# Keys' inverse roots on GpSimd, queries straight behind the keys, raw weights through SyncE, sums of cells in two halves

### What is the reference?

```python
k = jnp.einsum('btd,od->bto', x, Wk)...        # 2048 tokens, 4 groups of 64
v = jnp.einsum('btd,od->bto', x, Wv)...
q = _rms(q, q_norm_scale); k = _rms(k, k_norm_scale)   # x * rsqrt(mean(x*x) + EPS) * (1 + scale)
q = _rope(q, pos); k = _rope(k, pos)
k_blocks = k_blocks.at[blk, :, off, :].set(...)        # new keys into the paged pool
k_all = k_blocks[block_tables]...                      # and gathered back, as v_all
p = softmax(where(allowed, q k_all * SCALE, -inf)); o = p v_all
...
deltas = softmax(expert_atom_weights) @ atoms          # 8 experts x 4096 cells
weighted = deltas * sigmoid(importance)
contrib = segment_sum(xg * vals, rows)                 # cells can repeat: their sums are needed
out = xt @ W.T + contrib
```

### What was edited?

The inverse roots of the keys are made on GpSimd, by the bit trick and three Newton steps that the queries already used there; each of the 14 small instructions waits for the one before by a semaphore and not by a drain. ScalarE's `Sqrt` and VectorE's part are gone, and the squares run a pair of tiles ahead of the scaling. TensorE makes both query tiles back to back, the second in bank 2, ahead of the raw products. SyncE loads the raw weights where GpSimd did. The first batch's key transposes use banks 3 and 4. The cell sums come in two halves of 32 matmuls.

```diff
 # SyncE
             load_x(3)
+            sp.dma_start(gate0[:], ...); sp.dma_start(gate1[:], ...)
+            sp.dma_start(raw_wo, ...); sp.dma_start(raw_w1, ...); sp.dma_start(raw_b, ...)
             (atoms, load_q(0), mask_bc)
...
-            sp.wait_ge(S["bk"], uses(-1)["p1"] + 1)
+            sp.wait_ge(S["o_p1"], 1)
             load_q(1)
 # GpSimd
-            po.dma_start(...)                        # the five raw loads
+            def step(ins):
+                n = next(root_steps)
+                ins.then_inc(S["step"], 1)
+                po.wait_ge(S["step"], n)
+            def inverse_roots(src, out, k):
+                x, y, t = nw_x[:, 0:k], nw_y[:, 0:k], nw_t[:, 0:k]
+                step(po.tensor_scalar(x, src, 1.0 / HD, RMS_EPS, ALU.mult, ALU.add))
+                step(po.tensor_scalar(y.bitcast(I32), x.bitcast(I32), -0.5, 1597463007.0, ALU.mult, ALU.add))
+                for n in range(3):
+                    step(po.tensor_tensor(t, y, y, ALU.mult))
+                    step(po.tensor_tensor(t, t, x, ALU.mult))
+                    step(po.tensor_scalar(t, t, -0.5, 1.5, ALU.mult, ALU.add))
+                    if n < 2:
+                        step(po.tensor_tensor(y, y, t, ALU.mult))
+                return po.tensor_tensor(out, y, t, ALU.mult)
+            def key_roots(n):
+                r = slice(2 * (n % 2), 2 * (n % 2) + 2)
+                po.wait_ge(S["kv_sq"], 2 * n + 2)
+                wait(po, S["kv_nr"], 2 * n - 2)
+                inverse_roots(ss[:, r]..., rstd[:, r]..., 2 * NG).then_inc(S["rst"], 2)
...
+            for n in range(NT // 2):
+                key_roots(n)
             po.wait_ge(S["idx_ok"], 1)
             old_rows(0)
 # TensorE, opening
             project_q(opening, 0)
+            pe.wait_ge(S["kv_nr"], NT - 5)
+            queries(1, 2).then_inc(S["o_p1"], 1)
             pe.wait_ge(S["raw_dma"], 16 * 5)
             (raw products)
-            project_q(opening, 1)
-            (cell deltas)
             turn_q(opening, 0)
+            cell_deltas()
             pe.wait_ge(S2["kvd"][0], 64)
             for p in range(2):
-                turn_k(opening, p, 0)
-            pe.wait_ge(S["wgt_ok"], 1)
-            pe.wait_ge(S["att_w"], 16 * (2 * KC + 1))
+                turn_k4(ps[:, 3 + p, :], 0, p).then_inc(S["o_k"], 1)
 # TensorE, period 0 (att_w is waited for in period 1)
-                    if j == 5 and first:
-                        cell_sums(at)
+                    if j in (3, 5) and first:
+                        cell_sums(at, (j - 3) // 2)
 # ScalarE
-            def roots(n, xs):                        # Sqrt of the reciprocal
-            for n in range(NT // 2 - 1): squares x2; roots; scaled x2    (the last pair one by one)
+            squares(0), squares(1)
+            for n in range(NT // 2):
+                for t in (2 * n + 2, 2 * n + 3):
+                    if t < NT:
+                        squares(t)
+                for t in (2 * n, 2 * n + 1):
+                    scaled(t)
...
             squares_q(opening, 0)
+            ac.wait_ge(S["o_p1"], 1)
+            squares_of(1, 2)
             (copies of the raw products)
-            squares_q(opening, 1)
 # VectorE
-            def sums_k(n, first, xs):                # 6 small instructions and 5 drains for a pair
-            sums_k(0, 0, BOTH)
-            for n in range(NT // 2 - 1): index slice, sums_k(n + 1), rope_k x2
+            for n in range(NT // 2):
+                for x in range(2):
+                    rope_k(2 * n + x)
+                if n in (0, 1, 2, 3, 4): next(index)
+                if n in (2, 4):          next(index)
+                if n == 5: tables(0, tabq_a, tabq_b)
+                if n == 6: sparse_eq(0, 4)
...
             rope_q(0)
-            sparse_eq(0, 8)
             rope_q(1)
             outside(0); build_mask(0)
+            sparse_eq(4, 8)
             cell_weights()
```

More of the change, by code:

```diff
@@ L1 @@
+import itertools
 import numpy as np
@@ L104, in program @@
         wkv = words(R2, 0, [KC, D])
-        mark_w = words(R2, 5632, [2])
         tabk_a = words(R2, 5888, [NT, HD])
         tabk_b = words(R2, 6912, [NT, HD])
-        imp = words(R2, 7936, [ST, NE])
+        imp = words(R2, 5632, [ST, NE])
         wgt = words(R2, 15872, [ST, NE + 1])
@@ L117, in program @@
         nrm = [words(R2, 14336 + KD * s, [KD]) for s in range(2)]
-        sq = [words(R2, 14848 + KD * s, [KD]) for s in range(2)]
+        sq = [words(R2, base, [KD]) for base in (14848, 15104, 5120, 5376)]
         sin_t = words(R2, 15360, [NT, HD // 2])
@@ L206, in program @@
         tot = sb("tot", [P, ST, NE])
-        ss = sb("ss", [P, 2, NG])
-        rstd = sb("rstd", [P, 2, NG])
-        root = sb("root", [P, 2, NG])
+        ss = sb("ss", [P, 4, NG])
+        rstd = sb("rstd", [P, 4, NG])
         ssq = sb("ssq", [P, 16])
@@ L219, in program @@
         junk_a = sb("junk_a", [P, 4])
+        mark_w = junk_a[:, 2:4]
         lg = sb("lg", [P, 2, NE])
@@ L269, in program @@
                      "delta wgt_ok eqa cell_ok pre_w pre_c b1_p zdone r_end zrows mscat bk bc e_in e_lg e_row "
-                     "s_dot s_mx s_exp s_sc s_pt s_pe s_pv s_ot m_done att_w kv_mm kv_sq kv_nr rec rst root ssd p1r p1o q_ss q_nw q_rp xq "
+                     "s_dot s_mx s_exp s_sc s_pt s_pe s_pv s_ot m_done att_w kv_mm kv_sq kv_nr rst step p1r p1o o_p1 o_k o_kc q_ss q_nw q_rp xq "
                      "r_sel r_slot r_ok l_f l_ex l_mt k_mt r_l r_lexp acc_z xs_sc x2_sc w5 w1_ok b1_d b2_d fc1_d fc2_d c_rt c_rtc").split():
@@ L283, in wait @@
                 eng.wait_ge(semaphore, value)
-        USES = {"open": ("p0", "p1", "q0", "k0", "k1"),
[1 row of a table removed]
+        USES = {"open": ("p0", "q0"),
[1 row of a table added]
                 "mid": ("a0", "q1", "h0", "p0", "a1", "p1", "h1", "q0", "k0", "k1", "rt"),
@@ L347, in _ @@
             load_x(3)
+            sp.dma_start(gate0[:], d["gate0_t"].rearrange(chunked, p=P)).then_inc(S["raw_dma"], 16)
+            sp.dma_start(gate1[:], d["gate1"].rearrange(chunked, p=P)).then_inc(S["raw_dma"], 16)
+            sp.dma_start(raw_wo, d["wo"].rearrange(chunked, p=P)).then_inc(S["raw_dma"], 16)
+            sp.dma_start(raw_w1, d["w1"].rearrange(chunked, p=P)).then_inc(S["raw_dma"], 16)
+            sp.dma_start(raw_b, d["b_o"].rearrange(chunked, p=P)).then_inc(S["raw_dma"], 16)
             for x in range(2):
@@ L501, in _ @@
             chunked = "(k p) n -> p k n"
[L502 to L509, removed]
+            root_steps = itertools.count(1)
+            def step(ins):
[15 more added lines that the diff above has]
+                r = slice(2 * (n % 2), 2 * (n % 2) + 2)
+                flat = "p a b -> p (a b)"
+                po.wait_ge(S["kv_sq"], 2 * n + 2)
+                wait(po, S["kv_nr"], 2 * n - 2)
+                inverse_roots(ss[:, r].rearrange(flat), rstd[:, r].rearrange(flat), 2 * NG).then_inc(S["rst"], 2)
             def old_rows(b):
@@ L530, in scales @@
                 po.wait_ge(S["q_ss"], 2 * b + 2)
[L531 to L545, removed]
+                step(inverse_roots(ssq[:], nw_y[:], 16))
+                po.tensor_scalar(q_scale[:, b % 2, :], nw_y[:], -SCALE, None, ALU.mult).then_inc(S["q_nw"], 1)
             def over_rows(b):
@@ L680, in turn_k4, with queries @@
                 return m
+            def queries(t, b):
+                pe.wait_ge(S["xq"], 16 * (t // 2) + 16)
+                return chunks(ps[:, b, :], lambda k: xq[:, k, t % 2 * P:(t % 2 + 1) * P], lambda k: wq[:, k, :])
             def project_q(at, t):
-                pe.wait_ge(S["xq"], 16 * (t // 2) + 16)
                 wait(pe, bc, at[f"p{t % 2}"])
-                chunks(ps[:, 0, :], lambda k: xq[:, k, t % 2 * P:(t % 2 + 1) * P], lambda k: wq[:, k, :]).then_inc(bk, 1)
+                queries(t, 0).then_inc(bk, 1)
             def turn_q(at, t):
@@ L735, in project, with cell_deltas, cell_sums @@
                 half(x, 0).then_inc(bk, 1)
-            def cell_sums(at):
-                pe.wait_ge(S["wgt_ok"], 1)
+            at_v = atoms.rearrange("a (p t) -> a t p", t=ST)
+            def cell_deltas():
+                pe.wait_ge(S["pre_c"], 1)
+                pe.wait_ge(S["atoms_d"], 32)
+                pe.wait_ge(S["kv_nr"], NT)
+                for t in range(ST):
+                    for y in range(2):
+                        m = pe.matmul(ps[64 * y:64 * y + 64, 6 + y, t * NE:(t + 1) * NE], at_v[64 * y:64 * y + 64, t, :],
+                                      eaw_t[64 * y:64 * y + 64, :], start=True, stop=True)
+                m.then_inc(S["delta"], 1)
+            def cell_sums(at, x):
                 pe.wait_ge(S["eqa"], ST // 4)
-                wait(pe, bc, at["ct"])
-                for t in range(ST):
-                    m = pe.matmul(ps[:, 0, t * (NE + 1):(t + 1) * (NE + 1)], eq_all[:, t, :], wgt[:, t, :], start=True, stop=True)
+                pe.wait_ge(bc, at[f"ct{x}"])
```

(92 more changed lines are left out.)

### Where does the old version spend its time?

The page is one execution under the profiler, slowest core; times in us unless marked ns, Lnnn a source line. Parts: engine busy times, 40 slices in busy tenths (PEclk is TensorE's granted clock), DMA queues, the critical chain, the costliest instruction groups (busy, mean ns, idle before and its releaser), DMA issues.

```text
span 1098.0 us, 18432 instructions
## 1 busy us (share of the span) xinstructions
PE 939.5 (86%) x4690; PEld 608.3 (55%) x4691; DVE 557.5 (51%) x2242; ACT 419.0 (38%) x1283; POOL 329.3 (30%) x368
## 2 busy tenths in 40 slices
PE   6995899889999887509889997998299999999994
PEld 2463465555555444304335446887277777777772
DVE  4678657776767888443334441555323333333331
ACT  3452445655665555101111111221155444455540
POOL 3003215656753440302334430224112222121221
PEclk9986789999999999759999998999599999999998
DMA  8947323343334443258787755993733333423430
GB/s 282 313 192 239 110 59 78 99 127 92 99 93 154 147 135 123 95 173 251 204 206 142 128 88 177 354 370 126 225 74 69 62 58 71 75 58 70 77 45 0
DMA packets 76552, 152.12 MB, mean 139 GB/s; under 512 B 15719, under 2 KB 24599, under 8 KB 74832
## 3 DMA queue, kind: packets, MB, share of 16 engines
q1 hardware_dynamic: 38624, 84.87, 23.8%
q0 software_dynamic: 25520, 45.11, 19.9%
q10 hardware_dynamic: 12352, 21.51, 6.0%
HBM read 94.05 MB, written 69.00 MB: 148 GB/s over the span
## 4 chain that ended last, share of the span: by engine, by line
PE 57%; DVE 17%; DMA 9%; issue 8%; ACT 4%; DVEq 3%; SPq 1%; POOL 0%; ACTq 0%; POOLq 0%
PE ps L657 45%; DMA acc<-R,tok_i 5%; PE ps L663 4%; PE ps L723 2%; DVE R L1516 2%; DVE R L1534 2%; DVE R L1505 2%; PE ps L711 1%; DMA R<-rows 1%; ACT R L1011 1%; DMA rows<-zrow 1%; DMA new_kv<-R 1%; PE ps L704 1%; ACT R L968 1%; PE ps L743 1%
## 5 line engine op out<-in xcount | busy, mean ns | idle before, releaser
L657 PE MATMUL ps<-R 128*128 128x128 f32 (+4 forms) x2768 | 685.4, 404 | 28.9 <-DVE R L1400 13.0
L657 PEld LDWEIGHTS ps<-R 128*128 128x128 f32 x2768 | 420.7, 195 | 253.7 <-issue 238.4
L629 POOL DMA_INDIRECT out_x<-R,tok_i x39 | 60.4, 1548 | 253.0 <-DVEq L1859 157.2
L663 PE MATMUL ps<-ident,R 128*128 128x128 f32 x440 | 67.5, 286 | 74.9 <-DMA R<-rows 59.3
L663 PEld LDWEIGHTS ps<-ident,R 128*128 128x128 f32 x440 | 53.7, 147 | 108.7 <-issue 94.1
L1022 ACT ACTIVATE R<-R,nmx 128x384 f32<-128x384 f32 x128 | 78.3, 621 | 79.0 <-DVE nmx L1505 78.9
L558 POOL DMA_INDIRECT rows<-R,slot_i x64 | 65.1, 1018 | 140.9 <-ACT lg L1136 61.2
L629 POOL DMA_INDIRECT acc<-R,tok_i x39 | 60.5, 1551 | 133.8 <-DVE R L1768 130.0
L1505 DVE CUSTOM_DVE_ANT_0 R<-ps,R,q_scale 128x384 f32<-128x384 f32 x128 | 73.7, 613 | 34.3 <-issue 34.3
L711 PE MATMUL ps<-ident,R 128*128 128x128 f32 x384 | 57.7, 286 | 27.7 <-DVE R L1516 17.2
L1181 ACT ACT_TABLE_LOAD x18 | 23.1, 1283 | 148.2 <-PE ps L657 148.2
(11 more groups left out here) (292 smaller groups left out, 900.4 us busy)
## 6 DMA issues: line engine op xcount, KB each, us to landing
R<-rows SPq DMA_DIRECT2D x78, 258.0 KB, 3.3
R<-in_fc ACTq DMA_DIRECT2D x16, 1024.0 KB, 7.4
m_buf<-R SPq DMA_DIRECT2D x8, 1024.0 KB, 6.7
R<-m_buf SPq DMA_DIRECT2D x16, 512.0 KB, 4.8
R<-acc SPq DMA_DIRECT2D x32, 256.0 KB, 6.1
R<-in_x_t SPq DMA_DIRECT2D x4, 1024.0 KB, 9.8
R<-in_x_t SPq DMA_DIRECT2D x8, 512.0 KB, 3.4
new_kv<-R SPq DMA_DIRECT2D x16, 256.0 KB, 2.0
```

The costliest lines, as they stand in the source:

```text
L629: po.indirect_dma_start(out=sums[s], out_offset=bass.IndirectOffsetOnAxis(ap=tok_i[:, s:s + 1], axis=0), in_=y_sb[s], in_offset=None, boun ...
L657: m = pe.matmul(out, lhs(k), rhs(k), start=(k == 0 and first), stop=(k == KC - 1 and last))
L663: m = pe.transpose(out[:, k * P:(k + 1) * P], src[:, k * P:(k + 1) * P], ident[:])
```

### How fast was the old version?

| what | value |
|---|---|
| median of 3 runs | 1097.27 us (1095.62 to 1097.56) |
| the profiled execution's own time | 1099.74 us |
| its span in the profile | 1098.0 us |
| TensorE (PE) busy | 939.5 us, 86% |
| VectorE (DVE) busy | 557.5 us, 51% |
| ScalarE (ACT) busy | 419.0 us, 38% |
| GpSimd (POOL) busy | 329.3 us, 30% |
| mean granted TensorE clock | 0.935 |

### What happened to the run time?

New time over old: 0.9891, so faster.

The changed kernel takes 1086.05 us (median of four, 1082.06 to 1088.24), the kernel before 1097.41 us (1095.62 to 1099.34). The ratio is 0.9891, with a 95% interval of 0.9867 to 0.9914: 11.4 us faster.

A forecast was written before the change was run, and what follows sets the result against it. TensorE was taken to bound the opening: 74.5, raw products to 85.6, cell deltas to 94, transposes to 97 instead of 113.5; 1 to 2 us from the clock, queueing against it. Gain 15.5, forecast 1081.8 us, 8 in 10 between 1075 and 1091.

The forecast's parts named there:

- The gain of 15.5 us: Whole kernel: likeliest saving, from the earlier first score tile passed on by the periods, less possible DMA queueing.
- the keys should end near 80 us: Key loop before the first score tile: with roots on GpSimd, keys end near 80 us, about 10 earlier.
- a few us: Opening: DMA queueing of stores behind the raw loads, sharing one queue, can cost a few us.
- GpSimd's price, 5 to 6 us a pair: Key roots: fourteen small GpSimd instructions take 5 to 6 us a pair, under TensorE's 6.9, overlapped with ScalarE.
- The way to a slower kernel: Key roots: 0.65 us an instruction, 9 us a pair, keys end near 97, kernel about 1103 us; slower 0.04.
- TensorE's sum (97 us): Opening on TensorE: keys and queries until 74.5, raw products 85.6, cell deltas 94, key transposes 97; first score tile there.
- the 12.55 us of idle time ahead of the second query tile: TensorE after the raw products, kernel before: idles 12.55 us until VectorE has rotated the first query tile.
- Another 1 to 2 us: Opening on TensorE: 1 to 2 us more return because the clock no longer falls there.
- within 1 us: Cell sums: splitting them moves the same matmuls and is worth within 1 us.
- the periods pass the shift on: Periods behind the first score tile: they are TensorE's and should pass its earlier start on.

### Why was the prediction right, and where its sum was off?

**Main cause.** The keys' inverse roots on GpSimd, with ScalarE's squares a pair of tiles ahead, made the kernel faster. With this part alone in the kernel before it took 1083.65 us against 1097.76 on the same chip; with this part alone taken out of the changed kernel it took 1099.09 us against 1098.29, so nothing was left (some 3 us of that run's loss are its own: it put cell comparisons ahead of the first query rotation). Whether the third engine or the squares ahead gave more is not shown, since every run moved both. The loop over the keys went round between VectorE and ScalarE every 7.0 us, as long as TensorE needs for a pair, so the lag from its start never closed. With GpSimd in the middle and the squares a pair ahead, a pair took 5.35 us (32.1 us for six), and the last key was rotated at 84.92 us instead of 89.94.

**The direction and the range were right.** 1081.8 us was forecast, with 1075 to 1091; 1086.05 was measured. The gain of 15.5 us was put 4.1 us too high: the first score tile came 10.6 us sooner, at 102.86 us, not 16.5 at 97.

**The step that failed: "the keys should end near 80 us".** They ended at 84.92. Some 4 of the missing 4.9 us come from one wait: ScalarE may go on with the fifth tile only when the first store of keys has landed, and that was at 52.8 us instead of 48.4. The raw loads, moved to SyncE, stood behind its wait for the fourth key tile and were issued at 27.1 us instead of 20.1; from 20 to 27 us the DMA engines were busy for 0.47 instead of 1.02, and the store queued behind landed later. All nine traces part in this way: in the five kernels whose raw loads were issued from 19 or 20 us on, the share was 0.97 to 1.02 and ScalarE went on at 46.4 to 48.7 us; in the four that issued them behind the wait it was 0.43 to 0.50, and ScalarE went on at 52.8 to 55.6. The prediction allowed "a few us" because the stores would share one queue with the loads. The size was near, the mechanism was another: with the loads still in SyncE's queue, but issued ahead of that wait, ScalarE went on at 46.4 us, the last key was rotated at 81.5 and the kernel took 1078.5 us. The Trainium skill, DMA: Bandwidth & Descriptors, section Issuing engines are not separate DMA queues, says that copies from all issuing engines run on the same 16 DMA engines and that a second issuer saves only the time of issue. The runs agree: the same bytes in the stores' own queue delayed ScalarE no longer (46.4 us) once they were issued in time. With the loads on GpSimd, as before the change, the last key came at 80.75 us.

**GpSimd's price, 5 to 6 us a pair, was a little low for very unequal pairs.** The prediction's own numbers, fourteen instructions of 0.30 us with 0.15 idle before each, make 6.3 us. Measured were 3.95 us with VectorE idle, 8.41 us for the last pair, and 6.1 us on average over the last four. With the cell comparisons moved away from that pair it took 7.04 us, and the two instructions that had met them 0.20 us each instead of 0.99 and 0.80. The way to a slower kernel that the prediction named, 0.65 us for an instruction with its semaphore, was approached only in the last pair (0.60).

**TensorE's sum (97 us) lacked two waits.** It took the gather of the new rows as landed near 92 us and the first query tile as rotated in time. TensorE waited 4.96 us for the rotation, since VectorE first waits until all stores of keys have landed, and 1.23 us for the gather, which landed at 99.96 us, 6.94 after the last issue. Both hang on the end of the keys. With the raw loads back on GpSimd the last key came at 80.75 us and the first score tile at 97.05, the sum as it was forecast, and TensorE waited 0.56 us for the rotation and not at all for the gather.

**The order of TensorE was worth little beside the roots.** The prediction's sum takes roots and order together and prices neither alone; it has the 12.55 us of idle time ahead of the second query tile, and the slow 5.95 us of that tile, gone. Put alone into the kernel before, the order gave about 5 us (1092.1 us, ratio 0.9952); taken out of the changed kernel it moved the first score tile by 3.7 us and the time by no more than the scatter. TensorE had been idle because the keys were late: with the order alone it no longer waited for bank 0, but idled 9.99 us ahead of the first query transpose.

**The clock gave nothing back behind the query tiles.** The second query tile did come out of the lower clock, as the end of a block at full clock (granted 1.00 from 69.5 to 74.6 us, about 3.5 us a tile). Another 1 to 2 us were expected because the clock would no longer fall. It fell all the same. TensorE had been busy without a gap since 10.5 us and was on the raw products, matmuls of 8 columns, when the granted clock went down (0.97 from 74.6 to 80.0 us, 0.50 from 80.0 to 85.5). It stayed at 0.50, the lower level of 1.2 GHz, up to the first score tile, and was 0.81 on average in period 0 (granted clock, as a share of 2.4 GHz, is the number before the DMA share):

```profile
74.00:85.60 11.60, 11.55 (x107) 10.65 (x105) 10.64 (x28) 5.40 (x43) 8.25 (x13) 0.74 0.50 162
85.60:102.86 17.26, 10.23 (x141) 9.44 (x141) 10.70 (x23) 2.73 (x12) 11.30 (x20) 0.50 0.95 331
102.86:149.22 46.36, 42.21 (x210) 25.96 (x210) 30.34 (x108) 22.82 (x84) 10.88 (x22) 0.81 0.30 109
```

The same stage of the kernel before had 0.82:

```profile
113.46:159.43 45.97, 41.24 (x210) 26.01 (x210) 30.10 (x106) 22.67 (x84) 10.59 (x21) 0.82 0.22 67
```

These rows also judge the halves of the cell sums: period 0 took 45.97 us before and 46.36 after, so the split shows no gain, as forecast ("within 1 us"). No run undid it alone.

**That the periods pass the shift on was right.** Through the next six periods the traces stay 11 to 12.5 us apart. The spans of the two profiled executions differ by 15.8 us and not by 10.6; 4.5 us of that arose in the last period, where the granted clock differed (0.78 and 1.00, below). Whether the change has a part in that was not tested.

### What carries over to other kernels?

When two engines hand small work to and fro, compare the time of one round with the pace of the engine that feeds them: if they are equal, a lag from a late start stays to the end. A third engine that takes the middle of the round, with the first one running ahead, can then be worth more than the busy time it takes over. A DMA that moves to another issuing engine also moves in that engine's program: look for the wait that it lands behind and at the DMA share of the microseconds in which it was issued before, since a hole there is paid by everything queued later. Idle time ahead of a TensorE instruction is worth only what the next thing it waits for leaves of it.

### What did the runs show of the hardware?

**Small GpSimd instructions stretch to the length of VectorE's, where these read two tensors in SBUF.** An instruction on 128x8 took 0.20 us with VectorE idle, 0.43 us beside its 0.42 us additions of two SBUF tensors, and 0.80 and 0.99 us beside the comparisons of 3.85 us for four. The Trainium skill, SBUF — State Buffer, section SBUF: two separate sides, says that the port pair that the two share is an exclusive lock for a whole instruction, also against a VectorE instruction with two SBUF inputs. The trace agrees, with these numbers; the run with the comparisons moved shows it for the two instructions there.

**A semaphore step is a little cheaper than a drain.** With VectorE away, GpSimd's 16-column instructions followed each other every 0.36 us with drains in the kernel before and every 0.30 us with semaphore steps in the changed one. No run compared the two by themselves.

**The same stretch of the last period ran at different clocks in different kernels' executions.** Between the last two counts of the periods the kernel before took 22.6 us and the changed one 18.0. The stages:

```profile
436.00:459.00 23.00, 16.95 (x70) 11.61 (x70) 9.70 (x44) 4.79 (x13) 4.46 (x4) 0.78 0.26 92
```

```profile
424.00:442.00 18.00, 12.35 (x71) 8.67 (x72) 9.28 (x42) 4.30 (x11) 4.07 (x4) 1.00 0.31 116
```

The granted clock was 0.78 and 1.00, with the same work. Among the other profiled executions this stretch took 22.4 us with the roots back, 22.5 with the order back, 21.3 with the roots alone, 19.7 with the loads earlier, 19.6 with the loads on GpSimd, and 18.0 both with the comparisons later and with the order alone. It does not follow the roots. It could follow TensorE's order: with the new order it was 18.0 to 19.7 us in five of six kernels (22.4 in the sixth), with the old order 21.3 to 22.6 in all three. The timed runs speak against that: with the roots alone, in the old order, the kernel took no longer than the changed one (1083.65 and 1086.05 us) from nearly the same first score tile. Each kernel was profiled once, so it is not shown that the same kernel takes both. The difference of 4.6 us is as large as much of the scatter of each kernel's times (1082.06 to 1088.24 for the changed one), so single times a few microseconds apart say little here. What decides it was not tried.
